# An eight-core decoder layer: softmax weights times V as one float32 product instead of float16 parts, no rotation of Q and K, x added by TensorE, and a new order

## The chip, the cores and the metric

The kernel runs on the eight cores of one Trainium2 chip. Each core takes an eighth of the batches and all the weights; the cores exchange nothing. The metric is the device time of the slowest core in microseconds (us). TensorE is called PE below, VectorE DVE, ScalarE ACT, GpSimd POOL, and SP is the queue that issues most transfers.

## The reference, cut to what matters

x is (64, 64, 128): 64 batches of 64 tokens. A core has 8 batches, 512 tokens.

```python
def _rope(x):                    # x: (batch, head, token, 8)
    H = x.shape[1]               # the position is the head's number, not the token's
    freqs = jnp.arange(H)[:, None] * inv_freq[None, :]
...
# attention, 16 heads of depth 8, on the layer-normed x
q = _rope(q)
k = _rope(k)
scores = jnp.einsum('bhtd,bhsd->bhts', q, k) / jnp.sqrt(jnp.float32(D))
attn = jax.nn.softmax(scores, axis=-1)
out = jnp.einsum('bhts,bhsd->bhtd', attn, v)
return out @ w_fc + b_fc
...
x = x + attention(_layernorm(x))
x = x + _layernorm(x) * decayed_running_sum(ctx * ctx)
# experts: h = relu(xn @ W1 + b1); logits = h @ W2 + b2; the expert with the largest logit
# gives xn @ expert_W[e] + expert_b[e]
x = x + experts(_layernorm(x))
```

Q and K of one head are turned by the same angles, since the angle depends on the head alone. A rotation of both by the same angle leaves their dot product as it was.

## The kernel before

The 512 tokens of a core are four tiles of 128 tokens (two batches each), numbered t = 0 to 3. There is no loop over them in the program's order: each engine has its own hand-written list of stage calls such as `scores(1)` or `weigh(0)`, and semaphores join the engines. An engine works its list strictly in order, so a stage that waits holds all that is listed behind it.

A tile goes through these stages. DVE takes mean and variance of x (`stats1`, `mean1`), POOL the inverse root (`root1`: an add and a power), DVE the norm (`norm1`). PE transposes it (`xT_turn`), ACT copies it out of PSUM (`xT_copy`), PE makes Q and K (`project`, L982 and L988 or L993) with weights that DVE has rotated (`rotate`, `rotated`, L403 to L411), and V (`project_v`, L1006). Q and K are split into float16 parts high and low (ACT `hi`, L774; DVE `lo`, L467), transposed together (`qkT_turn`, L1021) and copied (`qkT_copy`, L787). PE makes the scores twice: once with tokens in rows, from which DVE takes the maxima (`scores`, L1027; `maximum`, L497), and once transposed (`scores_T`, L1061). The maxima are turned and subtracted by a matmul (`mT_turn`, L1070; `mT_copy`, L795; `subtract`, L1081). ACT takes the exponential twice from the same PSUM bank, into float32 ET (`exp`, L802) and float16 EH (`high`, L811), and DVE or POOL forms EL = ET - EH (`low`, L483, L491 and L329). V is kept as two float16 parts as well (ACT L783, DVE L476). `weigh` and `weigh_low` (L1095, L1097, L1110) multiply EH with both parts of V and EL with the high part: 24 matmuls of 128x128 weights and 36 columns per tile. Both batches of a tile go through each of them, and only half of the result is used.

DVE then divides by the sums (`invert`, `divide`, L505, L514), PE transposes and projects (`attT_turn`, L1117; `project_out`, L1121, L1124), DVE adds x (`add1`, L520). The second norm's result is not formed: `gate` and `add2` fold it into the gated sum (L527, L533). The third norm (`norm3`, L538) feeds `x3T_turn` (L1129), `hidden` (L1135), `logits` (L1143, L1144) and all eight experts (`experts_a`, `experts_b`, L1153 for the bias and L1154). DVE finds the largest logit and a one-hot mask (`route`, `candidates`, `foremost`, `one_hot`), and the wanted expert is picked by multiply-adds on DVE (L572) and, for four of the eight, by scaled copies on ACT (L836) with sums on POOL (L353, L355). `add3` (L606) forms the output tile.

Zero matmuls that nobody reads (`keep_warm`, L922, 256 columns each) stand between the stages of PE: 16 and 3 at the start and groups of three later, 61 in all. `ps_q`, `ps_k`, `ps_s`, `ps_e`, `ps_c` and `ps_d` are PSUM banks; `ps_s` and `ps_e` are two banks each.

## Time and profile before

| | |
|---|---|
| median of 3 runs | 59.65 us (59.61 to 59.71) |
| the profiled execution | 59.88 us |
| its span on the slowest core (core 1) | 58.1 us |
| spans of the eight cores | 56.1 to 58.1 us |
| instructions | 1674 |

The span goes from the core's first instruction to its last; 1.78 us of the profiled execution lie around it. Busy time says how long an engine had work in flight. Matmuls overlap, so a PE that is busy all the time may still not be at its peak; the start of one group to the start of the next says better what a group costs. All rows further down are of core 1, where nothing else is said.

### The profile page before, as it was taken

To read this page: it belongs to the slowest core of one execution; us is meant where nothing else is said; L and a number is where in the kernel's file an instruction comes from. 1 tells how busy PE (TensorE), PEld (TensorE's weight loads), DVE (VectorE), ACT (ScalarE), POOL (GpSimd) and SP (SyncE) were. 2 spreads that over 40 slices of the span, in tenths; PEclk is the share of its full clock that TensorE was granted. 3 is DMA by queue.
4 is the path that set the end of the run, shared out by engine and by line. 5 is a ranking of instruction groups with operands and counts; after the bars stand their busy time and mean duration, and the time that the engine had idled before them with its cause. 6 is when DMAs were issued, how large, how long until landed. Compare 5 with 4: busy or idle time off the path is not lost.

```text
span 58.1 us, 1674 instructions; the slowest of 8 cores (56.1 to 58.1 us)
## 1 busy us (share of the span) xinstructions
PE 47.5 (82%) x617; PEld 32.7 (56%) x617; DVE 39.4 (68%) x139; ACT 28.1 (48%) x77; POOL 35.0 (60%) x77
## 2 busy tenths in 40 slices
PE   2994449999999999989989899899599986998000
PEld 1772238665776877767776576657284524445000
DVE  1034994440089294689856999896998788899940
ACT  1620132336149699949988645960143704940000
POOL 6949729998988940986098994107542384483000
PEclk9999975555899999999999999999999999999975
DMA  0363761002910000000000000000000000001102
GB/s 0 121 200 110 176 121 16 22 2 48 291 34 0 0 0 11 0 0 0 17 6 6 0 0 11 0 0 0 0 0 11 0 0 0 0 0 45 45 25 65
DMA packets 4014, 2.01 MB, mean 35 GB/s; under 512 B 768, under 2 KB 4006, under 8 KB 4006
## 3 DMA queue, kind: packets, MB, share of 16 engines
q1 hardware_dynamic: 3862, 1.71, 11.6%
q10 hardware_dynamic: 144, 0.20, 1.0%
q8 instruction: 5, 0.08, 0.6%
q14 instruction: 3, 0.02, 0.2%
HBM read 1.64 MB, written 0.26 MB: 33 GB/s over the span
## 4 chain that ended last, share of the span: by engine, by line
PE 32%; DVE 29%; ACT 13%; POOL 9%; issue 7%; DMA 5%; POOLq 0%; DVEq 0%; ACTq 0%
DMA X<-in_x_dram 5%; DVE mine L572 5%; POOL rstd L346 4%; PE ps_d L922 4%; ACT ET L802 3%; ACT EH L811 3%; DVE st L445 3%; POOL EL L329 3%; PE ps_d L958 3%; PE ps_k L1021 2%; PE ps_q L1006 2%; DVE O L606 2%; ACT parts L774 2%; DVE xn L538 2%; POOL ve L343 2%
## 5 line engine op out<-in xcount | busy, mean ns | idle before, releaser
L343 POOL TENSOR_TENSOR ve<-mv,eps_sb 128x1 f32<-128x1 f32 x12 | 3.2, 270 | 9.2 <-DVE mv L451 9.2
L922 PE MATMUL ps_d<-still 128*128 128x256 f16 x37 | 7.7, 364 | 1.1 <-DVE still L430 1.1
L346 POOL TENSOR_TENSOR rstd<-ve,half 128x1 f32<-128x1 f32 x12 | 6.7, 562 | 0.9
L329 POOL TENSOR_TENSOR EL<-ET,EH 128x512 f16<-128x512 f32 x3 | 3.9, 1295 | 4.0 <-ACT ET L802 2.2
L922 PEld LDWEIGHTS ps_d<-still 128*128 128x128 f16 x37 | 4.3, 128 | 2.5 <-DVE still L430 1.1
L497 DVE TENSOR_REDUCE mx<-ps_s 128x8 f32<-128x512 f32 x8 | 5.3, 684 | 0.1
L802 ACT ACTIVATE ET<-ps_e 128x512 f32<-128x512 f32 x8 | 4.9, 612 | 0.7 <-PE ps_e L1081 0.6
L811 ACT ACTIVATE EH<-ps_e 128x512 f16<-128x512 f32 x8 | 4.7, 605 | 0.3 <-PE ps_e L1081 0.3
L787 ACT COPY qkT<-ps_k 128x1024 f16<-128x1024 f16 x4 | 4.0, 1005 | 1.1 <-PE ps_k L1021 0.9
L1154 PE MATMUL ps_s<-ew_sb,x3T 128*128 128x512 f32 x8 | 4.1, 592 | 0.0
L467 DVE TENSOR_TENSOR parts<-ps_q,parts 128x256 f16<-128x256 f32 x4 | 1.6, 409 | 3.6 <-ACT parts L774 3.6
L476 DVE TENSOR_TENSOR V<-ps_q,V 64x128 f16<-64x128 f32 x8 | 2.4, 300 | 2.3 <-ACT V L783 2.1
L1061 PE MATMUL ps_e<-qkT 32*64 32x64 f16 x128 | 3.5, 194 | 0.0
L1061 PEld LDWEIGHTS ps_e<-qkT 32*64 32x64 f16 x128 | 2.6, 107 | 1.2 <-issue 0.6
L774 ACT CAST parts<-ps_q 128x256 f16<-128x256 f32 x4 | 1.5, 372 | 3.5 <-PE ps_q L988 3.5
L783 ACT CAST V<-ps_q 64x128 f16<-64x128 f32 x8 | 2.3, 284 | 1.8 <-PE ps_q L1006 1.7
L353 POOL TENSOR_TENSOR pairs<-late 128x256 f32<-128x256 f32 x3 | 2.2, 722 | 1.6 <-ACT late L836 1.4
L467 DVE TENSOR_TENSOR parts<-ps_k,parts 128x256 f16<-128x256 f32 x4 | 1.7, 420 | 2.1 <-ACT parts L774 2.1
L1081 PE MATMUL ps_e<-mT,shift_sb 128*128 128x128 f16 x32 | 3.1, 219 | 0.0
L1027 PE MATMUL ps_s<-qkT 32*64 32x64 f16 x128 | 3.0, 196 | 0.1
L483 DVE TENSOR_TENSOR EL<-ET,EH 128x512 f16<-128x512 f32 x4 | 2.9, 736 | 0.0
L1021 PE MATMUL ps_k<-id,parts 128*128 128x128 f16 x32 | 2.9, 243 | 0.0
(155 smaller groups left out, 136.5 us busy)
## 6 DMA issues: line engine op xcount, KB each, us to landing
ew_sb<-in_L_ffn_expert_W_dram SPq DMA_DIRECT2D x1, 512.0 KB, 5.0
X<-in_x_dram SPq DMA_DIRECT2D x4, 64.0 KB, 3.0
C<-in_ctx_dram SPq DMA_DIRECT2D x1, 256.0 KB, 4.4
out_dram<-O SPq DMA_DIRECT2D x4, 64.0 KB, 1.6
early_sb<-in_early_dram ACTq DMA_DIRECT2D x1, 192.0 KB, 3.1
w_sb<-in_L_attn_w_qkv_dram SPq DMA_DIRECT2D x1, 128.0 KB, 3.0
late_sb<-in_late_dram SPq DMA_DIRECT2D x1, 68.0 KB, 3.8
w_sb<-in_L_attn_w_qkv_dram SPq DMA_DIRECT2D x1, 64.0 KB, 3.3
```

Source lines behind the costliest of these rows:

```text
L329: g.tensor_tensor(EL[:, t, jj, :, :], ET[:, t, jj, :, :], EH[:, t, jj, :, :], ALU.subtract).then_inc(S[f"low{jj}"], 1)
L343: g.tensor_tensor(ve[:, n - 1, t, :], mv[:, n - 1, t, 1:2], eps_sb[:, :], ALU.add).then_inc(S[f"ve{n}"], 1)
L346: g.tensor_tensor(rstd[:, n - 1, t, :], ve[:, n - 1, t, :], half[:, :], ALU.pow).then_inc(S[f"rstd{n}"], 1)
L467: v.tensor_tensor(mine[:, :, lo_slots, :], src, mine[:, :, hi_slots, :], ALU.subtract).then_inc(S[f"lo_{name}"], 1)
L497: v.tensor_reduce(mx[:, t, jj, :], ps_s[jj][:, :].rearrange("p (h s) -> p h s", s=T), AX_X, ALU.max).then_inc(S[f"mx{jj}"], 1)
L787: sc.copy(qkT[:, t, :, :, :].rearrange("p q g t -> p (q g t)"), ps_k16).then_inc(S["qkT"], 1)
L802: sc.activation(ET[:, t, jj, :, :].rearrange("p g t -> p (g t)"), ps_e[jj][:, :], ACT.Exp, scale=SCALE).then_inc(S[f"exp{jj}"], 1)
L811: sc.activation(EH[:, t, jj, :, :].rearrange("p g t -> p (g t)"), ps_e[jj][:, :], ACT.Exp, scale=SCALE).then_inc(S[f"high{jj}"], 1)
L922: mm(ps[:, 0:WARM_COLS], still[:, 0:P], still[:, :], start=True, stop=True)
L1021: last = nc.tensor.transpose(ps_k16[:, at:at + P], src, id16[:, :])
L1061: last = mm(ps_e[jj][T * h2:T * h2 + T, at:at + T], qkT[rows, t, 1, g, tok], qkT[rows, t, 0, g, tok], start=(g == 0 and b == 0), stop=Fals ...
L1154: return mm(y, x3T[:, t, :], ew_sb[:, es, :].rearrange("p e n -> p (e n)"), start=False, stop=True)
```

## The change

- The rotation of the weights and biases of Q and K is gone, with its table (the transfer for `ident` is 64 KB instead of 192 KB). `project` uses `w_sb` and `b_sb` as they come. Its bias is a float32 matmul for all four tiles; it was a bfloat16 one for tiles 2 and 3.
- `weigh` multiplies float32 ET with float32 V, per batch: 16 products per tile with 64 columns of weights (the tokens of one batch) and 18 columns. EH, EL and the low part of V are gone. `project_v` makes V as 64x128 blocks with a zero for the other head, instead of 64x64.
- Q and K are transposed and copied apart (`turn`, `qT_copy`, `kT_copy`); the copy for K of tile 0 is on DVE.
- x is added by a float32 matmul with the identity in `project_out`. `stats2` reads PSUM, and ACT copies x1 out.
- `norm1` of tiles 1 to 3 is on POOL. Nine clears move from POOL to the head of DVE's list, ahead of `stats1(0)`.
- Experts are four products of 256 columns per tile instead of two of 512, with their biases listed apart. For tiles 0 and 1 DVE makes one product of 512 columns with the mask, and POOL sums; for tiles 2 and 3 DVE chains four multiply-adds; for tile 3 PE sums the four late experts.
- Zero matmuls: 28 ahead of `xT_turn(0)`, 6 more before the first scores, none between the stages after that, 8 at the very end; 42 in all.
- All five lists are in a new order.

```diff
-VCOL = 2 * 2 * FCOL
+VCOL = 2 * FCOL
...
-WARM_START = 16
-WARM_RUN = 3
+WARM_START = 26
...
+            def norm1(t):
+                pool.wait_ge(S["rstd1"], t + 1)
+                g.tensor_scalar(xn1[:, t, :], X[:, t, :], mv[:, 0, t, 0:1], rstd[:, 0, t, :], ALU.subtract,
+                                ALU.mult).then_inc(S["xn1_pool"], 1)
...
-            def rotate(qk):
...
-                signed = sin.rearrange("p (m e) -> p m e", e=2)
-                v.tensor_tensor(w_cos[:, cols], w_sb[:, cols], cos, ALU.mult).then_inc(S["w_parts"], 1)
-                for e in range(2):
-                    v.tensor_tensor(turned[:, :, e], swap[:, :, 1 - e], signed[:, :, e], ALU.mult).then_inc(S["w_parts"], 1)
...
-            def v_low(t):
-                for h2, name in ((0, "vl_up"), (1, "vl_down")):
-                    dve.wait_ge(S["v_down"], t + 1)
-                    src, (v_hi, v_lo) = v_views(h2, t)
-                    v.tensor_tensor(v_lo, src, v_hi, ALU.subtract).then_inc(S[name], 1)
-            def low(jj):
-                def stage(t):
-                    dve.wait_ge(S[f"exp{jj}"], t + 1)
-                    dve.wait_ge(S[f"high{jj}"], t + 1)
-                    v.tensor_tensor(EL[:, t, jj, :, :], ET[:, t, jj, :, :], EH[:, t, jj, :, :],
-                                    ALU.subtract).then_inc(S[f"low{jj}"], 1)
-                return stage
...
+            def kT_copy(t):
+                dve.wait_ge(S["kT_ps"], t + 1)
+                v.tensor_copy(qkT[:, t, 1, :, :].rearrange("p g t -> p (g t)"), ps_kT).then_inc(S["kT_dve"], 1)
...
-                for b, name in enumerate(("att_a", "att_b")):
-                    rows = slice(T * b, T * b + T)
-                    got = ps_c[rows, 0:PAIRS * VCOL].rearrange("p (g b h f) -> p b g h f", b=2, h=2, f=FCOL)[:, b]
-                    over = rec[rows, t, :].rearrange("p (g h) -> p g h", h=2)
-                    v.tensor_tensor(att[rows, t, :].rearrange("p (g h f) -> p g h f", h=2, f=DEPTH),
-                                    got[:, :, :, 0:DEPTH], over.unsqueeze(3).to_broadcast([T, PAIRS, 2, DEPTH]),
-                                    ALU.mult).then_inc(S[name], 1)
-            def add1(t):
-                dve.wait_ge(S["fc_ps"], t + 1)
-                v.tensor_tensor(x1[:, t, :], ps_c[:, 0:P], X[:, t, :], ALU.add).then_inc(S["x1"], 1)
+                got = ps_c[:, 0:HEADS * FCOL].rearrange("p (c f) -> p c f", f=FCOL)
+                v.tensor_tensor(att[:, t, :].rearrange("p (c d) -> p c d", d=DEPTH), got[:, :, 0:DEPTH],
+                                rec[:, t, :].unsqueeze(2).to_broadcast([P, HEADS, DEPTH]), ALU.mult).then_inc(S["att"], 1)
...
+            def product(t):
+                dve.wait_ge(S["mask"], t + 1)
+                dve.wait_ge(S["ya_ps"], 2 * t + 2)
+                y = ps_y[t][0][:, :].rearrange("p (e n) -> p e n", n=P)
+                v.tensor_tensor(mine[:, t, 0:4, :], y, mask[:, t, 0:4].unsqueeze(2).to_broadcast([P, HALF_EXPERTS, P]),
+                                ALU.mult).then_inc(S["mine"], 1)
...
             def v_copy(t):
-                if t == 0:
-                    act.wait_ge(S["v_ones"], 2)
                 act.wait_ge(S["v_ps"], t + 1)
-                for h2, name in ((0, "v_up"), (1, "v_down")):
-                    src, (v_hi, _) = v_views(h2, t)
-                    sc.copy(v_hi, src).then_inc(S[name], 1)
-            def qkT_copy(t):
-                act.wait_ge(S["qkT_ps"], t + 1)
-                sc.copy(qkT[:, t, :, :, :].rearrange("p q g t -> p (q g t)"), ps_k16).then_inc(S["qkT"], 1)
...
+            def qT_copy(t):
+                act.wait_ge(S["qT_ps"], t + 1)
+                sc.copy(qkT[:, t, 0, :, :].rearrange("p g t -> p (g t)"), ps_qT).then_inc(S["qT"], 1)
...
-            def high(jj):
-                def stage(t):
-                    if t in (0, 2, 3):
-                        act.wait_ge(S[f"e_ps{jj}"], t + 1)
-                    sc.activation(EH[:, t, jj, :, :].rearrange("p g t -> p (g t)"), ps_e[jj][:, :], ACT.Exp,
-                                  scale=SCALE).then_inc(S[f"high{jj}"], 1)
                 return stage
...
+            def x1_copy(t):
+                act.wait_ge(S["fc_ps"], t + 1)
+                act.wait_ge(S["st2"], t + 1)
+                sc.copy(x1[:, t, :], ps_c[:, 2 * P:3 * P]).then_inc(S["x1"], 1)
...
+            def warm(ps, run):
+                for _ in range(run):
+                    mm(ps[:, 0:WARM_COLS], still[:, 0:P], still[:, :], start=True, stop=True)
+            def idle(ps, name, count, run):
+                pe.wait_ge(S[name], count)
+                warm(ps, run)
...
+                        pe.wait_ge(S["one"], 1)
+                        pe.wait_ge(b_in, 16)
...
-                        if t == 0:
-                            pe.wait_ge(S["one"], 1)
-                            pe.wait_ge(S[("bq_rot", "bk_rot")[qk]], 1)
-                        last = mm(ps, one_row[:, :], b_rot[:, cols], start=False, stop=True)
-                    else:
-                        if t == 2:
-                            pe.wait_ge(S["ones"], 1)
-                            pe.wait_ge(S["b_rows"], 1)
-                        last = mm(ps, ones_rows[:, :], b_rows[:, cols], start=False, stop=True)
...
             def project_v(t):
-                if t == 0:
-                    pe.wait_ge(S["w_v"], 2)
-                if t <= 1:
-                    pe.wait_ge(S["lo_q"], t + 1)
+                pe.wait_ge(S["w_v"], 2)
+                pe.wait_ge(S["xT"], t + 1)
+                if t:
+                    pe.wait_ge(S["mT1"], t)
                 for b in range(2):
                     for h2 in range(2):
-                        at = 2 * P + T * b
-                        last = mm(ps_q[T * h2:T * h2 + T, at:at + T], xT[:, t, T * b:T * b + T], w_v[:, h2, :],
+                        at = P * b
+                        last = mm(ps_s[1][T * h2:T * h2 + T, at:at + P], xT[:, t, T * b:T * b + T], w_v[:, h2, :],
                                   start=True, stop=True)
...
-            def weigh(t):
...
+            def weigh(jj):
+                def stage(t):
+                    pe.wait_ge(S["v_high"], t + 1)
+                    pe.wait_ge(S[f"exp{jj}"], t + 1)
+                    if t == 0:
+                        pe.wait_ge(S["v_ones"], 2)
+                        pe.wait_ge(S["b_out"], 1)
+                    else:
+                        pe.wait_ge(S["x1"], t)
                     for g in range(QUADS):
-                        cols = slice(VCOL * (HALVES * g + jj), VCOL * (HALVES * g + jj) + VCOL)
-                        mm(ps_c[:, cols], EH[:, t, jj, g, :], V[:, t, 0, cols], start=(jj == 0 and g == 0), stop=False,
-                           skip_group_check=True)
-                        mm(ps_c[:, cols], EH[:, t, jj, g, :], V[:, t, 1, cols], start=False, stop=False,
-                           skip_group_check=True)
-            def weigh_low(t):
-                for jj in range(HALVES):
-                    if jj and t == tiles - 1:
-                        if t == 3:
-                            pe.wait_ge(S["low_last"], 1)
-                    else:
-                        pe.wait_ge(S[f"low{jj}"], t + 1)
-                    for g in range(QUADS):
-                        cols = slice(VCOL * (HALVES * g + jj), VCOL * (HALVES * g + jj) + VCOL)
-                        last = mm(ps_c[:, cols], EL[:, t, jj, g, :], V[:, t, 0, cols], start=False, stop=True,
-                                  skip_group_check=True)
-                last.then_inc(S["pv_ps"], 1)
+                        pair = HALVES * g + jj
+                        for b in range(2):
+                            tok = slice(T * b, T * b + T)
+                            last = mm(ps_c[tok, VCOL * pair:VCOL * pair + VCOL], ET[:, t, jj, g, tok],
+                                      V[:, t, b, VCOL * pair:VCOL * pair + VCOL], start=True, stop=True)
+                    if jj:
+                        last.then_inc(S["pv_ps"], 1)
+                return stage
...
+                pe.wait_ge(fc_in, 48)
+                pe.wait_ge(S["o_rows"], 1)
+                mm(ps_c[:, 2 * P:3 * P], attT[:, t, :], wfc[:, :], start=True, stop=False)
+                mm(ps_c[:, 2 * P:3 * P], ident, X[:, t, :], start=False, stop=False)
+                mm(ps_c[:, 2 * P:3 * P], ones_rows[:, :], o_rows[:, :], start=False, stop=True).then_inc(S["fc_ps"], 1)
...
+            def sum_late(i):
+                def stage(t):
+                    pe.wait_ge(S["late"], HALF_EXPERTS * t + i + 1)
+                    pe.wait_ge(S["x1"], tiles)
+                    last = mm(ps_c[:, 0:P], ident, mine[:, t, HALF_EXPERTS + i, :], start=i == 0,
+                              stop=i == HALF_EXPERTS - 1)
+                    if i == HALF_EXPERTS - 1:
+                        last.then_inc(S["late_ps"], 1)
+                return stage
```

PE's list at its start. `L922` of before and `L862` of after are zero matmuls; `L1006` and `L911` make V; `L1027` and `L929` are the scores, `L958` and `L873` the decayed sum over the context. Before:

```order
L922 MATMUL ps_d<-still 128x256 x19
L971 MATMUL ps_q<-early_sb,xn 128x128
L922 MATMUL ps_c<-still 128x256 x3
...
L1006 MATMUL ps_q<-w_v,xT 64x64 x4
L922 MATMUL ps_d<-still 128x256 x3
L1021 MATMUL ps_k<-id,parts 128x128 x8
L962 MATMUL ps_c<-wfc,bv_sb 3x128
L971 MATMUL ps_q<-early_sb,xn 128x128
L958 MATMUL ps_d<-kv,late_sb 128x512
```

After:

```order
L862 MATMUL ps_d<-still 128x256 x28
L886 MATMUL ps_q<-ident,xn 128x128
...
L911 MATMUL ps_s<-w_v,xT 64x128 x4
L922 MATMUL ps_q<-id,parts 128x128 x4
L862 MATMUL ps_d<-still 128x256
L922 MATMUL ps_k<-id,parts 128x128 x4
L862 MATMUL ps_d<-still 128x256 x3
L886 MATMUL ps_q<-ident,xn 128x128
L862 MATMUL ps_d<-still 128x256 x2
L929 MATMUL ps_s<-qkT 64x64 x16
L969 MATMUL ps_e<-qkT 64x64 x16
```

The decayed sum and the projections of tile 1 stood ahead of the first scores; now they stand behind them.

ACT's list from the first exponentials on. `L811` is EH, `L802` and `L739` are ET, `L783` and `L717` copy V, `L787`, `L722` and `L726` the transposed Q and K, `L761` and `L699` the decayed sum. Before:

```order
L811 ACTIVATE EH<-ps_e 128x512
L761 COPY rs<-ps_d 128x512
L802 ACTIVATE ET<-ps_e 128x512
L811 ACTIVATE EH<-ps_e 128x512
L802 ACTIVATE ET<-ps_e 128x512
L783 CAST V<-ps_q 64x2x8x8 x2
L795 ACTIVATE mT<-ps_s 8x128
L787 COPY qkT<-ps_k 128x1024
```

After:

```order
L699 COPY rs<-ps_d 128x512
L733 ACTIVATE mT<-ps_s 8x128 x2
L712 CAST parts<-ps_k 128x32x8
L712 CAST parts<-ps_q 128x16x16
L739 ACTIVATE ET<-ps_e 128x512 x2
L717 COPY V<-ps_s 128x32x8
L722 COPY qkT<-ps_q 128x512
L726 COPY qkT<-ps_k 128x512
L703 COPY xT<-ps_q 128x128
```

Four exponentials per tile became two; the rest of the list moved up around them.

DVE's list at its end. `L606` and `L574` form the output, `L547` and `L526` take the largest logit, `L563` and `L543` make the mask, `L571`, `L572` and `L561` pick the expert. Before:

```order
L547 TENSOR_REDUCE top<-ps_e 128x1
L606 TENSOR_TENSOR O<-mine 128x128
L553 SCALAR_TENSOR_TENSOR pick<-ps_e,top,late_sb 128x8
L606 TENSOR_TENSOR O<-mine 128x128
L559 TENSOR_REDUCE top<-pick 128x1
L563 TENSOR_SCALAR mask<-pick,top 128x8
L572 SCALAR_TENSOR_TENSOR mine<-ps_s,mask,x 128x128
L571 TENSOR_SCALAR mine<-ps_s,mask 128x128
L572 SCALAR_TENSOR_TENSOR mine<-ps_s,mask,mine 128x128 x6
L606 TENSOR_TENSOR O<-mine 128x128 x2
```

After:

```order
L526 TENSOR_REDUCE top<-ps_d 128x1
L533 SCALAR_TENSOR_TENSOR pick<-ps_d,top,late_sb 128x8
L539 TENSOR_REDUCE top<-pick 128x1
L543 TENSOR_SCALAR mask<-pick,top 128x8
L561 SCALAR_TENSOR_TENSOR mine<-ps_s,mask,x 128x128
L561 SCALAR_TENSOR_TENSOR mine<-ps_s,mask,mine 128x128 x2
L574 TENSOR_TENSOR O<-folded,mine 128x128
L561 SCALAR_TENSOR_TENSOR mine<-ps_s,mask,mine 128x128
L574 TENSOR_TENSOR O<-ps_c,mine 128x128
```

The eight picks of the last tile became four, and the output of tiles 0 and 1 left the list for POOL's.

## Rows read from the trace of the kernel before

**Rows 1.** Spans and granted clock of three cores.

```profile
core 1: 58.1 us, clock 0.922
core 3: 56.7 us, clock 0.968
core 6: 56.1 us, clock 0.983
```

**Rows 2.** Stretches of core 1: length, busy of each engine, clock, DMA.

```profile
5.00:10.00 5.00, 2.70 (x15) 2.05 (x15) 4.19 (x19) 0.96 (x5) 3.54 (x12) 0.81 0.52 115
10.00:15.00 5.00, 5.00 (x27) 2.85 (x26) 1.28 (x4) 2.10 (x5) 4.74 (x11) 0.51 0.20 47
20.00:25.00 5.00, 4.85 (x119) 3.76 (x118) 3.36 (x8) 4.89 (x13) 2.74 (x5) 1.00 0.01 3
```

**Rows 3.** The chain that ended last, first 33 us: start, length, what.

```profile
8.45 0.21 DVE w_rot L411
8.71 0.80 PE ps_k L982 x2
11.95 0.85 PE ps_k L1021 x8
13.72 1.53 PE ps_d L958 x2
15.25 0.22 PE ps_q L982 x2
15.47 0.23 PE ps_q L988 x2
16.14 0.27 PE ps_s L1027 x16
16.85 0.38 PE ps_q L1006 x8
17.23 0.55 PE ps_k L1021 x8
18.11 0.37 PE ps_e L1061 x16
28.94 1.60 POOL EL L329
```

**Rows 4.** The timeline: start, length, engine, line, out<-in, count.

```profile
1.06 4.01 PE L922 MATMUL ps_d<-still 128*128 128x256 f16 x19 [1.06 <-DVE still L430]
5.21 0.45 DVE L456 TENSOR_SCALAR xn<-X,mv,rstd 128x128 f32<-128x128 f32 x1 [1.04 <-POOL rstd L346]
5.94 0.49 PE L922 MATMUL ps_c<-still 128*128 128x256 f16 x3
22.34 0.45 PE L1006 MATMUL ps_q<-w_v,xT 128*64 128x64 f32 x8
39.77 0.37 PE L1110 MATMUL ps_c<-V,EL 128*128 128x36 f16 x8
```

**Rows 5.** Groups by line and shape: busy, mean ns, idle before.

```profile
L811 ACT ACTIVATE EH<-ps_e 128x512 f16<-128x512 f32 x8 | 4.7, 605 | 0.3 <-PE ps_e L1081 0.3
L836 ACT ACTIVATE late<-ps_k,mask 128x128 f32<-128x128 f32 x8 | 2.3, 375 | 0.0
```

**Rows 6.** The same chain, from the attention of tile 3 on.

```profile
41.97 0.30 PE ps_c L1117
48.40 0.30 PE ps_e L1129
48.70 0.22 PE ps_k L1153
48.91 0.86 PE ps_k L1154 x2
53.02 0.24 DVE mask L563
55.56 0.29 DVE O L606
```

More of the change, by code:

```diff
@@ L147, in decoder_layer @@
         mask = sb("mask", [P, tiles, EXPERTS])
[L148 to L150 removed]
+        mine = sb("mine", [P, tiles, EXPERTS, P])
+        folded = sb("folded", [P, tiles, HALF_EXPERTS, P])
         O = sb("O", [P, tiles, P])
@@ L563, in one_hot @@
                 v.tensor_scalar(mask[:, t, :], pick[:, t, :], top[:, t, 1:2], None, ALU.is_equal).then_inc(S["mask"], 1)
-            def expert(t, e):
-                half, i = divmod(e, HALF_EXPERTS)
-                y = ps_y[t][half][:, P * i:P * i + P]
-                to, mark = mine[:, t, half, :], mask[:, t, e:e + 1]
-                if half and not i:
-                    return v.tensor_scalar(to, y, mark, None, ALU.mult)
-                return v.scalar_tensor_tensor(out=to, in0=y, scalar=mark, in1=to if i else x2[:, t, :], op0=ALU.mult, op1=ALU.add)
@@ L625, in _ @@
+            select0, select1, select2, select3 = (select(i) for i in range(HALF_EXPERTS))
+            still_zero(0)
+            clear(0)
+            clear_eb(0)
+            v_sums(0)
+            v_ones(0)
+            v_ones(1)
             stats1(0)
@@ new lines, in _ @@
+            mT_turn0, mT_turn1 = mT_turn(0), mT_turn(1)
+            subtract0, subtract1 = subtract(0), subtract(1)
+            weigh0, weigh1 = weigh(0), weigh(1)
+            sum_late0, sum_late1, sum_late2, sum_late3 = (sum_late(i) for i in range(HALF_EXPERTS))
+            expert_bias0, expert_bias1 = expert_bias(0), expert_bias(1)
+            experts0, experts1, experts2, experts3 = (experts(n) for n in range(4))
+            pe.wait_ge(S["still"], 1)
+            warm(ps_d, WARM_START)
```

980 lines of the change are left out of this document (468 added, 512 removed).

## The prediction

> **What bounds the kernel now.** I read the cores first, then the stretches of core 1, then the chain that ended last, and went to the timeline for single starts. The cores show that the same program takes 56.1 us where the granted clock stays high to the end (0.983), 56.7 at 0.968 and 58.1 at 0.922 [rows 1]: a low stretch of the clock costs up to 2.0 us, and the slowest core counts. The stretches place it on core 1: the clock is 0.81 from 5 to 10 us, where PE is busy 2.70 of 5.00 us, and 0.51 from 10 to 15 us, which is the lower of its two levels, 1.2 GHz, nearly throughout; from 20 us on it is 1.00, 2.4 GHz [rows 2].
>
> The chain falls into three pieces.
> - Head, to the first scores at 16.14 us. The normed x is ready at 5.21 + 0.45 = 5.66 [rows 4], but K's projection starts at 8.71, as soon as its rotated weights are there (8.45 + 0.21) [rows 3]. Then it runs on PE at half clock: transposes 0.85, which take 0.55 later, and the decayed sum 1.53, all ahead of the scores [rows 3].
> - Middle, from there to the last product with V: tile 3's closes at 39.77 + 0.37 = 40.14 [rows 4]. No single engine binds. From 20 to 25 us PE is busy 4.85 and ACT 4.89 of 5.00 us [rows 2]; later the chain waits 1.60 us for one EL on POOL [rows 3].
> - Tail: attention of tile 3 transposed at 41.97, its third norm transposed at 48.40, output at 55.56 + 0.29 = 55.85 [rows 6]. To the span's end at 58.1 is 2.25 us, the last transfer out.
>
> **The head after.** Without rotation, K's and Q's projections wait only for the transposed x. Two things stand against that. DVE now clears nine areas ahead of `stats1(0)`; no row of DVE clears that much, so I bound it by 0 (it is done before x lands) and 0.6, and take 0.3. And 28 zero matmuls stand ahead of `xT_turn(0)` instead of 19. The 19 take 4.01 us, 0.21 each; the three at 5.94 take 0.49, of which the last one's own 0.27 leaves 0.11 of spacing [rows 4]. Nine more cost 9 x 0.11 = 1.0 or 9 x 0.21 = 1.9, so PE is free at 5.07 + 1.0 = 6.1 or at 7.0, while x is ready at 5.66 + 0.3 = 6.0. I take 6.3.
>
> **PE's own work after**, per tile at full clock, start to start: transposing x 0.25 (a guess between 0.11 and 0.3); Q and K 2 x (0.22 + 0.23) = 0.9; transposes 0.55; scores 0.7, in two halves of which the row shows one as 0.27; scores transposed 2 x 0.37; two turns of the maxima 0.3; subtraction 0.45, a little under the transposes, which have its shape; output projection with x 0.5, two float32 products at the projections' 0.22 and a small bfloat16 one; its transpose 0.14 [rows 3].
> - V: 8 float32 instructions on 64 columns take 0.38 start to start with what follows, and of 0.45 in flight the last one's own latency is some 0.22, so their own spacing is about 0.03 [rows 3, 4]. With 128 columns I double the spacing and keep the rest: 0.6. If the two halves of the array don't overlap it is 8 x 0.11 = 0.9.
> - Weights times V: 16 float32 products are 32 instructions, as every float32 product in the rows is two [rows 3]. The nearest row is V's own, of the same 64-column weights in alternating halves: 0.03 each, 1.05 with the changes of shape. Its whole row divided by eight, 0.38 / 8 = 0.0475, gives 1.5. Before, 24 float16 instructions cost 24 x (0.37 / 8) = 1.1 at most by the row of the last eight [rows 4], and some 0.6 if the last one's latency of about 0.18 is taken off it. So this step costs PE 0 to 0.9 us per tile more, 0.45 as taken.
>
> Together 0.25 + 0.9 + 0.55 + 0.7 + 0.74 + 0.3 + 0.45 + 0.5 + 0.14 + 0.6 + 1.05 = 6.2 us per tile, 24.7 for four. Once: decayed sum 0.86 (the same shape as an expert product [rows 6]), bias through the output projection 0.2, six zero matmuls 0.7. Of the experts, three products of 256 columns (0.43 each), four biases (0.22 each) and 0.4 of small ones are listed ahead of the last `weigh`: 2.5 [rows 6]. Sum 29.0 us.
>
> The skill has a rule against this. *The Trainium skill, "TensorE: Matmul & The Clock Gate", sections "LDWEIGHTS (loading the stationary operand)" and "Weight-path perf modes — Fast Weight Load (FWL) and DoubleRow", says that a weight load takes its columns over 1.2 ns, and that the fast load is off for float32 and for fewer than 128 weights. By that estimate 32 loads of 64 columns cost 32 x 53 ns = 1.7 us per tile, 0.65 more than taken, which would put the sum 2.6 us higher.* The trace has 8 such loads with their products inside 0.38 us, 0.0475 each at most [rows 3], less than that rule gives; the mechanism, a product bound by its weight load, is the first rival below.
>
> **The other engines after.** ACT loses eight EH of 0.605 alone, some 0.5 in a row, and gets four copies of x1, and in the tail four more late experts of 0.375 [rows 5]: about 0.8 us per tile less in the middle, out of the 4.89 in 5.00 [rows 2]. DVE loses five EL, V's low part, the rotation, x's addition and half of the divisions and picks. POOL's EL of 1.60 is gone from between exponential and product. So PE with 6.2 us per tile is what remains late, and its 27 zero matmuls (27 x 0.11 = 3.0 us) that stood between stages pay for the dearer products. What PE still waits for: tile 0's hops through ACT and DVE up to its first scores, which I put at 10 us; the context's square on POOL, now behind three norms; the copies of Q and K and the exponentials of tiles 1 and 2. I sum short waits of 0.2 to 0.5 us there to 1.8. Then the last `weigh` closes at 6.3 + 29.0 + 1.8 = 37.1, against 40.14: 3.0 us earlier. The head's 6 us are not all gained, since the middle was ACT's and becomes PE's.
>
> **The tail after.** 40.14 to 41.97 was 1.83 us, as DVE was busy with other tiles; division in one instruction directly behind makes it 0.75: -1.1. From there to the transposed third norm I expect no gain (6.4 us): a hop through DVE's addition is gone, but project_out(3) is listed behind two transposes that need tile 0's pick, and POOL's sums stand ahead of the last root. From the transposed norm to the mask (53.02 + 0.24 - 48.40 = 4.86 [rows 6]) experts come in pieces of 0.43 instead of pairs of 0.86, and no output of other tiles stands between on DVE: 3.6, so -1.2. Picks: four in a chain with ACT and PE beside them take as long as eight did in two chains: 0. So -2.3.
>
> **Sum.** 59.88 - 3.0 - 2.3 = 54.6 for the profiled kind of execution, 54.4 against the median, which is 0.23 lower. That takes the clock as high throughout, worth up to 2.0 us more in the head of before [rows 1]; part of that is in the 3.0 already. PE is now fuller between 6 and 10 us than the 2.70 of 5.00 that went ahead of the fall [rows 2], so it may stay up, but on eight cores one low stretch is enough; I add 0.3: **54.7 us**.
>
> **Rivals.**
> - *Weight loads bind PE.* 1.5 instead of 1.05 per tile for the weighing and 0.9 instead of 0.6 for V: 0.75 x 4 = 3.0 us, nearly all of it on the path since PE has no zero matmuls left to give: 57.5. For it: both are new shapes. Against: V's row. Chance 0.16.
> - *The clock falls as on core 1.* Two low stretches while tile 0 and 1 pass: 2.0 us less the 0.3 counted, 56.4. For: the head is made of short PE pieces with hops between. Chance 0.14.
> - *PE's waits hide each other and the tail gains at the third norm too*: 1.2 less waits and 1.2 less tail, 52.4. For: DVE and POOL have more room. Chance 0.12.
> - *Slower.* Each float32 instruction of the weighing takes what a full 128x128 one does, 0.11 (0.22 for two [rows 3]), because a switch between halves of the array empties it: 32 x 0.11 = 3.5 instead of 1.05 per tile, +9.8 over four, 64 us. It decides from 0.03 + 5.0 / 128 = 0.07 per instruction on, where the gain is used up. V's row, which switches in the same way, speaks against it. Chance 0.03.
> - *It does nothing*, gains given back in the middle by ACT, which keeps some 4.2 us per tile and now has Q's and K's copies apart in its list. Chance 0.01.
>
> The forecast itself has 0.54. Its own range is 53.2 to 56.0; with the rivals 52.3 to 57.6. A difference under 0.2% can't be told from none here. Faster by more than that: 0.54 + 0.16 + 0.14 + 0.12 = 0.96, less a little for the rivals' own spread, 0.95; within: 0.01; slower: 0.04.
>
> **What would show it.** First scores near 10 us and at clock 1.00 from 6 us on; weigh's 16 instructions of half a tile in about 0.5 us; the last weigh closed near 37; from there to the output 13.4 us instead of 15.7; PE's work in the middle without zero matmuls still near full, ACT well under. I am wrong if weigh's spacing is over 0.05, if the clock is low beyond 10 us, or if PE stands idle over 3 us in the middle.

## The result, and the profile after

The changed kernel took **53.54 us, median of 4 executions (53.40 to 54.37)**; the kernel before took 59.67 beside it (59.61 to 59.71). The ratio is 0.8965, 95% interval 0.8939 to 0.8992. Every ratio here compares undisturbed executions alone (in others the cores of a die ran at a lower clock), so it can differ from the quotient of the medians. Forecast were 54.7 us, with an own range of 53.2 to 56.0. The time lies in that range, but 1.2 us under the number, and the parts of the sum are further off than the sum.

Three cores of the profiled execution (53.62 us). Each row is core, span, granted clock:

```profile
core 0: 51.8 us, clock 1.000
core 2: 51.6 us, clock 1.000
core 5: 51.6 us, clock 0.992
```

Against [rows 1] the eight cores stand within 0.2 us of each other, where they stood 2.0 us apart, and none shows a low clock. From here on it is core 0, one of the two slowest. Three stretches of it (window, length, busy time of PE, PEld, DVE, ACT and POOL with instructions, clock, DMA):

```profile
6.40:10.18 3.78, 3.42 (x32) 2.38 (x31) 2.23 (x7) 2.35 (x8) 3.49 (x8) 1.00 0.52 101
10.18:35.40 25.22, 24.27 (x536) 20.03 (x535) 14.49 (x41) 14.54 (x43) 12.91 (x28) 1.00 0.10 25
35.40:49.87 14.47, 12.55 (x73) 9.24 (x72) 11.67 (x38) 6.53 (x24) 8.50 (x15) 1.00 0.03 9
```

The cuts are those of the prediction: first scores, last product with V closed, output written. In the middle PE is busy 24.27 of 25.22 us, ACT 14.54. In [rows 2] ACT had 4.89 of 5.00 us beside PE's 4.85: of the two, PE alone is full now.

The chain that ended last (start, length, what), of which these pieces answer to [rows 3] and [rows 6]:

```profile
10.41 0.80 POOL xn L321
11.21 1.02 POOL kv L301
12.27 1.13 PE ps_d L873 x2
...
14.95 0.59 PE ps_s L911 x8
...
16.12 1.04 PE ps_c L1007 x32
...
17.43 0.27 PE ps_s L929 x15
17.70 0.21 PE ps_e L969 x13
...
17.96 0.17 PE ps_s L929 x13
18.13 0.25 PE ps_e L969 x15
18.38 0.26 PE ps_c L1015
...
34.33 1.07 PE ps_c L1007 x32
...
39.28 1.28 DVE x L514
...
41.45 0.67 POOL folded L337
42.12 0.52 POOL rstd L315
42.66 0.48 DVE xn L519
43.19 0.33 PE ps_d L1033
...
47.30 0.24 DVE mask L543
...
49.58 0.29 DVE O L574
```

The first three rows are a piece of the chain that the prediction had only among its short waits: POOL norms tiles 1 to 3, then multiplies the context, and only then can PE take the decayed sum. `L911` is V, in 0.59; `L1007` is a tile's weighing, 32 instructions in 1.04. From 17.43 to 18.38 both kinds of scores of a tile (`L929`, and `L969` transposed) pass in 0.95, the one kind listed between the halves of the other. The last weighing closes at 34.33 + 1.07 = 35.40, and the output is written at 49.58 + 0.29 = 49.87.

Two pairs of rows of the timeline, each a POOL row and the DVE row beside it, hold what went wrong in the tail (start, length, engine, line, operation, shapes):

```profile
39.16 1.26 POOL L328 TENSOR_TENSOR folded<-mine 128x512 f32<-128x512 f32 x1
39.28 1.28 DVE L514 SCALAR_TENSOR_TENSOR x<-gated,rstd,x 128x128 f32<-128x128 f32 x1 [0.51 <-POOL rstd L315]
...
43.54 1.26 POOL L328 TENSOR_TENSOR folded<-mine 128x512 f32<-128x512 f32 x1
43.77 1.06 DVE L543 TENSOR_SCALAR mask<-pick,top 128x8 f32<-128x8 f32 x1
```

`L514` takes 0.35 for the other three tiles and `L543` 0.23 for the other three; the slow `L543` is tile 2's mask, which stands on DVE ahead of tile 3's. Here each ends just behind POOL's sum of 512 columns: 39.16 + 1.26 = 40.42 and 39.28 + 1.28 = 40.56; 44.80 and 44.83.

### The profile page after: what moved, and what is told of

It reads as the page before. It is cut to its first block, busy times and chain, and to the rows that moved or that the text cites. A ratio compares the mean times of both kernels' runs of the same rounds, so it can differ in the third digit from the quotient of the medians.

```text
span 51.8 us, 1809 instructions; the slowest of 8 cores (51.6 to 51.8 us)
## 1 busy us (share of the span) xinstructions
PE 45.6 (88%) x666; PEld 35.5 (69%) x666; DVE 32.2 (62%) x105; ACT 25.0 (48%) x76; POOL 26.5 (51%) x60
## 4 chain that ended last, share of the span: by engine, by line
PE 38%; DVE 20%; POOL 14%; issue 7%; DMA 7%; SPq 4%; ACT 4%; DVEq 1%; POOLq 0%
DMA X<-in_x_dram 7%; PE ps_c L1007 6%; POOL rstd L315 5%; POOL xn L321 4%; DVE x L514 3%; DVE mine L561 3%; PE ps_k L1077 3%; PE ps_e L988 3%; DVE mx L487 2%; PE ps_s L911 2%; PE ps_c L1085 2%; PE ps_d L873 2%; PE ps_s L929 2%; POOL kv L301 2%; PE ps_e L969 2%
## 5 line engine op out<-in xcount | busy, mean ns | idle before, releaser
L862 PE MATMUL ps_d<-still 128*128 128x256 f16 x42 | 8.0, 345 | 1.2 <-DVE still L409 1.0
L862 PEld LDWEIGHTS ps_d<-still 128*128 128x128 f16 x42 | 5.0, 125 | 3.0 <-DVE still L409 1.0
L1007 PEld LDWEIGHTS ps_c<-V,ET 128*64 128x64 f32 x128 | 4.1, 137 | 1.1 <-issue 0.8
L739 ACT ACTIVATE ET<-ps_e 128x512 f32<-128x512 f32 x8 | 4.7, 612 | 0.2 <-PE ps_e L988 0.2
L1007 PE MATMUL ps_c<-V,ET 128*64 128x18 f32 x128 | 4.6, 213 | 0.0
L1077 PE MATMUL ps_s<-ew_sb,x3T 128*128 128x256 f32 x16 | 4.4, 388 | 0.0
L770 ACT ACTIVATE mine<-ps_s,mask 128x128 f32<-128x128 f32 x8 | 2.3, 370 | 3.4 <-DVE mask L543 3.4
L745 ACT COPY attT<-ps_c 128x128 f32<-128x128 f32 x4 | 1.1, 268 | 5.1 <-PE ps_c L1015 5.1
L929 PE MATMUL ps_s<-qkT 32*64 32x64 f16 x128 | 3.5, 195 | 0.0
L969 PE MATMUL ps_e<-qkT 32*64 32x64 f16 x128 | 3.3, 192 | 0.0
L770 ACT ACTIVATE mine<-ps_k,mask 128x128 f32<-128x128 f32 x8 | 2.8, 377 | 1.0 <-DVE mask L543 1.0
L514 DVE SCALAR_TENSOR_TENSOR x<-gated,rstd,x 128x128 f32<-128x128 f32 x4 | 2.3, 584 | 1.5 <-POOL rstd L315 1.5
L733 ACT ACTIVATE mT<-ps_s 8x128 f16<-8x128 f32 x8 | 1.9, 262 | 2.1 <-PE ps_s L978 2.0
L1077 PEld LDWEIGHTS ps_s<-ew_sb,x3T 128*128 128x128 f32 x16 | 2.7, 191 | 0.2
L969 PEld LDWEIGHTS ps_e<-qkT 32*64 32x64 f16 x128 | 2.8, 107 | 0.0
L929 PEld LDWEIGHTS ps_s<-qkT 32*64 32x64 f16 x128 | 2.4, 105 | 0.4 <-issue 0.2
```

What stands on the lines that cost most here:

```text
L514: v.scalar_tensor_tensor(out=x2[:, t, :], in0=gated[:, t, :], scalar=rstd[:, 1, t, :], in1=x1[:, t, :], op0=ALU.mult, op1=ALU.add).then_in ...
L739: sc.activation(ET[:, t, jj, :, :].rearrange("p g t -> p (g t)"), ps_e[jj][:, :], ACT.Exp, scale=SCALE).then_inc(S[f"exp{jj}"], 1)
L770: sc.activation(mine[:, t, e, :], ps_y[t][1][:, P * i:P * i + P], ACT.Copy, scale=mask[:, t, e:e + 1]).then_inc(S["late"], 1)
L862: mm(ps[:, 0:WARM_COLS], still[:, 0:P], still[:, :], start=True, stop=True)
L929: return mm(ps[tok, at:at + T], qkT[rows, t, 0, g, tok], qkT[rows, t, 1, g, tok], stop=False, skip_group_check=True, **how)
L969: last = mm(ps_e[jj][T * h2:T * h2 + T, at:at + T], qkT[rows, t, 1, g, tok], qkT[rows, t, 0, g, tok], start=(g == 0 and b == 0), stop=Fals ...
```

## The experiments

Spans by core and the granted clock are those of each run's profiled execution. Where cores of one run differ in clock, cores at 1.000 are compared with the 51.6 us of the changed kernel. Ratios are against the kernel before on the same chip.

**1. Is PE's work on the path? (e1_weigh_twice)** Each product with V is issued twice.

```diff
-                    for g in range(QUADS):
+                    for g in [g for g in range(QUADS) for _ in range(2)]:
```

> The changed kernel, with each half of the weighing issued twice over (the second pass writes the same result), so PE gets another 32 instructions per tile, 1.04 us by the chain's row of the changed kernel. Theory A, PE alone binds the middle: nearly all of 4 x 1.04 = 4.2 us is on the path, 53.5 + 3.4 to 4.2 = 57 to 57.7. Theory B, other engines bind the middle and PE has room: under 1.5 us more, below 55.

59.14 us (58.87 to 60.43), ratio 0.993 (0.9894 to 0.9966). Cores at clock 1.000 span 55.6 to 56.1 us, those at 0.97 span 57.0 to 57.1. Tile 3's weighing on core 4:

```profile
37.08 2.05 PE L1007 MATMUL ps_c<-V,ET 128*64 128x18 f32 x64
```

It was 1.11 in flight for 32. So the second 32 cost 0.94 a tile, 3.8 over four, and the span grows by 4.0 to 4.5 where the clock stayed at 1.000: what PE is given more in the middle is paid in full, as theory A has it. The time is above A's 57.7, since four cores ran at 0.97 and end some 1 us later still. Together this spends nearly the whole gain, so the price of the product was indeed the point on which the sign hung.

**2. Has ACT room? (e2_exp_twice)** EH's exponential is put back ahead of each ET, its result unused.

```diff
+        EH = sb("EH", [P, tiles, HALVES, QUADS, P], F16)
+                    sc.activation(EH[:, t, jj, :, :].rearrange("p g t -> p (g t)"), ps_e[jj][:, :], ACT.Exp,
+                                  scale=SCALE)
```

> The changed kernel, with ACT taking each exponential a second time into a float16 tile that nobody reads, as before: eight more activations at about 0.5 us in a row. Theory A, PE binds and ACT has room for about 0.8 us per tile: 0.5 to 2 us more, 54 to 55.5. Theory B, ACT binds the middle of the changed kernel still: all 4 us show, 57.5.

57.83 us (56.51 to 58.62); no interval. Cores at clock 1.000 span 54.6 to 54.7 us: 3.0 more, for 8 x 0.5 = 4 us of ACT. A stretch of core 4's chain:

```profile
21.64 0.49 ACT qkT L723
22.13 0.50 ACT EH L740
22.63 0.49 ACT ET L742
23.12 0.48 ACT qkT L727
23.60 0.28 ACT V L718
23.88 0.50 ACT EH L740
24.38 0.50 ACT ET L742
```

Neither theory's number: 3.0 lies between A's 2 and B's 4. The prediction had this wrong: that ACT has room by its busy share does not mean that ACT's instructions are off the path. The exponential comes before the product, and what is put between them is paid at three quarters of its price. PE's busy time from 10 to 35 us fell from 23.77 to 22.21 on core 4, so PE waits for ACT there. In the new order, leaving out the second exponential is thus a real part of the gain, beside the zero matmuls that PE lost.

**3. What do the zero matmuls cost? (e3_zeros_back)** 27 of them, by three, ahead of nine stages of the middle.

```diff
+            def zeros(_):
+                pe.wait_ge(S["rs"], 1)
+                warm(ps_d, 3)
+            zeros(0)
             turn_q(1)
...
+            zeros(0)
             weigh0(0)
```

> The changed kernel, with 27 zero matmuls put back between the stages of tiles 0 to 2, in nine groups of three. Theory A, PE binds: 27 x 0.11 = 3.0 us less what falls into waits, 2.2 to 3.0 us more, 55.7 to 56.5. Theory B, they fall into idle time as zero matmuls are meant to: under 0.8 us more.

56.47 us (56.35 to 56.62), ratio 0.948 (0.9427 to 0.9534); cores 54.3 to 54.5, +2.8. 27 x 0.11 = 3.0: they count nearly in full, as the prediction had it. Between first scores and the last product with V, however, the kernel before had only 21 of them (seven groups of three); the other six stood in its head.

**4. What does the rotation cost? (e4_rotation_back)** The ten rotation steps on DVE, the sine and cosine columns in the first transfer, and the waits of the projections are put back.

```diff
-                        pe.wait_ge(w_in, 16)
+                        pe.wait_ge(S["w_rot"], qk + 1)
                         pe.wait_ge(S["one"], 1)
-                        pe.wait_ge(b_in, 16)
+                        pe.wait_ge(S["b_rot"], qk + 1)
...
             norm1(0)
+            rotate(0)
+            rotate_bias(0)
+            rotated(0)
+            rotated_bias(0)
```

> The changed kernel, with weights and biases of Q and K rotated again on DVE ahead of the second tile's statistics, and the whole table loaded. Theory A, the head of the path was the rotation: K's projection waits about 3 us longer and the following tiles' norms too, so 2.5 to 3.5 us more, 56 to 57, and up to 2 more if the clock falls in the longer gap. Theory B, the head is hidden because the decayed sum waits for the context anyway: under 1 us more.

57.66 us (57.65 to 57.71), ratio 0.968 (0.9618 to 0.9742). Four cores span 54.2 (+2.6) at clock 0.993 to 1.000, the other four 55.7 to 55.9 at 0.966 to 0.969. So the rotation costs 2.6 us, and on some cores 1.5 to 1.7 more. The 2.6 do not come by K's projection: first scores move from 9.86 (core 4 of the changed kernel) to 11.68 (core 2 here), 1.8. By the rows they come by DVE's statistics, which feed POOL: its product of the context, behind three norms, ends at 13.60 + 1.04 = 14.64 instead of 10.93 + 1.04 = 11.97, 2.7 later, and PE stands idle for it for 1.74 us. Where the clock falls it does so behind this idle stretch (0.73 from 15 to 20 us on core 3), but all eight cores have that stretch and four keep 1.00. What parts them is not shown.

**5. The float32 product alone (e5_before_f32).** In the kernel before: V's and the exponentials' low parts go, the weighing takes 32 float32 instructions, the order stays.

```diff
-VCOL = 2 * 2 * FCOL
+VCOL = 2 * FCOL
-        V = sb("V", [P, tiles, 2, PAIRS * VCOL], F16)
+        V = sb("V", [P, tiles, 2, PAIRS * VCOL])
-            high0(0)
-            low0(0)
-            weigh_low(0)
...
```

> The kernel before, in its old order and with its rotation and zero matmuls, with this part alone changed: weights and V in float32, 16 products of 64 columns of weights and 18 columns per tile; EH, EL and the low part of V gone, V made by one ACT copy. Theory A, the splits on ACT, DVE and POOL bound the middle together with PE: 1.5 to 3 us less, 56.7 to 58.2. Theory B, the part pays only with the new order, as PE's dearer products eat it: 59.2 to 60.

59.87 us (59.49 to 59.94), ratio 1.0191 (1.0087 to 1.0296). The part that names the change gives nothing by itself, and by the interval costs 1 to 3%. Its price is as in the changed kernel (the 128 instructions of `L1071` mean 213 ns in flight, as those of `L1007`). From first scores to the last product with V closed it is 24.62 us on core 3 (15.76 to 39.27 + 1.11), where it was 24.07 before (16.07 to 40.14): 0.55 more. PE was busy 4.96 and 4.96 of 5.00 us from 15 to 25 us there, where zero matmuls still stood; what DVE, ACT and POOL were spared lay beside a PE that had no room. A part of the cost is not the product's: cores 1 and 3 end at 57.6 and 57.7, the others at 56.0 to 56.9, and on core 3 K's projection takes 0.80 and V 1.12 at a recorded clock of 1.00, which run 11 takes up.

**6. The clock of before (e6_before_fuller_head).** The kernel before with 21 more zero matmuls in its head, where PE waited.

```diff
-WARM_START = 16
+WARM_START = 23
+            for _ in range(8):
+                mm(ps_d[:, 0:WARM_COLS], still[:, 0:P], still[:, :], start=True, stop=True)
             project_q(0)
+            for _ in range(6):
+                mm(ps_d[:, 0:WARM_COLS], still[:, 0:P], still[:, :], start=True, stop=True)
```

> The kernel before, with 21 more zero matmuls between its start and K's first projection, mostly where PE stood idle. Theory A, part of the gain of the change is the clock: granted clock near 1.00 on all cores and 1.2 to 2 us less, 57.7 to 58.5. Theory B, the clock falls all the same or its fall cost nothing that counts: 59.4 to 60.

58.40 us (58.15 to 59.10) against 59.59, ratio 0.9935 (0.9886 to 0.9983); the clock is 0.980 to 1.000, where [rows 1] have 0.922 to 0.983. The medians lie 1.2 us apart, which is theory A's number; by the interval of the ratio 0.1 to 0.7 us of the whole gain is the clock alone.

**7. Are the 28 zero matmuls at the start needed? (e7_fewer_zeros)**

```diff
-WARM_START = 26
+WARM_START = 17
```

> The changed kernel, with 19 zero matmuls at the start instead of 28. Theory A, the clock stays up because the head itself is fuller: 53.2 to 53.6, clock 1.00. Theory B, it is the nine more zero matmuls that hold it up: clock 0.92 to 0.97 on some cores and 1 to 2 us more.

54.25 us (54.17 to 55.45), ratio 0.9249 (0.9205 to 0.9293). Seven cores end at 51.6 to 51.7 as before, core 5 at 52.4 with first scores at 11.54. The recorded clock is 1.00 everywhere. Neither theory's number. The nine zeros cost nothing, and without them one core's head comes 1.7 us later than the 9.86 of four others (in two other executions three and five cores end at 52.2 to 52.4). How little of a late head reaches the end is taken up in run 10, why it is late in run 11.

**8. Two moves at once (e8_both_moved).** The decayed sum goes behind tile 1's projections (PE and ACT), and POOL's sums over tile 0's experts behind tile 3's last root. Run 9 and run 10 do one each.

> The changed kernel, with two moves: PE's decayed sum and ACT's copy of it stand behind the transposes of tile 1 instead of ahead of the first maxima, and POOL's two sums of tile 0 stand behind the last root instead of around it. By the rows of the changed kernel the first takes a wait of 0.8 us and 1.1 us of product off tile 0's path, of which the product comes back later on PE: 0.8 less. The second takes 0.9 us (an addition on DVE that took 1.28 beside POOL's sum) and up to 0.7 of queue off the tail. Theory A, both are on the path: 51.3 to 52.2. Theory B, the waits only move: 53.2 to 53.7.

53.55 us (53.20 to 53.71), ratio 0.9125 (0.9044 to 0.9207). The median is theory B's, but four cores end at 50.8 to 50.9, 0.7 less than the 51.6; the others at 51.1 to 51.9, with first scores as late as 10.90.

**9. Only POOL's sums moved (e9_folds_later).**

```diff
-            fold4(0)
             widen3(3)
-            fold2(0)
             root3(3)
+            fold4(0)
+            fold2(0)
             fold1(0)
```

> Only POOL's list changes: the first two sums over tile 0's experts stand behind the root of tile 3's third norm instead of ahead of it. Theory A (the tail lost its gain because DVE's last gated addition runs in 1.28 us beside POOL's sum of 512 columns instead of 0.35, and the root waits for a sum of 0.72): that addition takes 0.35 again, the mask of tile 3 is ready 1.4 us after the same start earlier than now (45.9 instead of 47.5), and the cores end at 50.8 to 51.1 instead of 51.6 to 51.8, since POOL's sums are then what is last. Rival B (the addition is slow for a reason of its own, such as PSUM read beside PE): it stays at 1.28, and the span at 51.6.

53.05 us (52.86 to 53.36), ratio 0.8966 (0.8886 to 0.9046); all eight cores end at 51.0 to 51.1, 0.6 less. Core 4:

```profile
39.02 0.35 DVE L514 SCALAR_TENSOR_TENSOR x<-gated,rstd,x 128x128 f32<-128x128 f32 x1 [0.51 <-POOL rstd L315]
...
40.85 1.27 POOL L328 TENSOR_TENSOR folded<-mine 128x512 f32<-128x512 f32 x1
...
41.39 0.81 DVE L519 TENSOR_SCALAR xn<-x,mv,rstd 128x128 f32<-128x128 f32 x1
...
42.26 0.33 PE L1033 MATMUL ps_d<-ident,xn 128*128 128x128 f32 x1 [0.16 <-DVE xn L519]
...
45.29 0.72 POOL L337 TENSOR_TENSOR folded<-folded 128x256 f32<-128x256 f32 x1
...
45.54 0.51 DVE L543 TENSOR_SCALAR mask<-pick,top 128x8 f32<-128x8 f32 x1
...
48.16 0.29 DVE L574 TENSOR_TENSOR O<-folded,mine 128x128 f32<-128x128 f32 x1 [0.76 <-POOL folded L341]
```

The addition `L514` is back at 0.35, with nothing changed but what POOL does beside it: theory A holds. Now it is `L519` that ends with POOL's sum (40.85 + 1.27 = 42.12 and 41.39 + 0.81 = 42.20), so the transposed norm comes 0.7 earlier than on core 4 of the changed kernel (42.94), not 0.9. Tile 2's mask (42.83) takes 0.23 again as well. Tile 3's is now the one beside a sum of POOL, takes 0.51 and is ready at 46.05 (forecast 45.9). By its spans this is the best version that was run, 0.6 ahead of the changed kernel; the ratios against the kernel before, 0.8966 and 0.8965, do not tell the two apart.

**10. Only the decayed sum moved (e10_sum_later).**

```diff
             bias_v(0)
-            decay_sum(0)
             mT_turn0(0)
...
             turn_k(1)
+            decay_sum(0)
             weigh0(0)
```

> Only the decayed sum over the context and its copy to SBUF are moved, from ahead of tile 0's maxima behind the projections of tile 1 (PE and ACT). Theory A (the 0.81 us that PE stands idle for POOL's product of the context near 11.2 us is made up by tile 1's work and costs the end nothing, as PE's backlog is what counts): 51.6 to 51.8, no change. Rival B (the idle time is lost at the end): the last product with V closes 0.8 us earlier and the cores end at 50.8 to 51.0.

54.11 us (53.96 to 54.23), ratio 0.9126 (0.906 to 0.9192); cores 51.4 to 52.3, all at clock 1.000. First scores and last weighing, first on cores 4 and 5 of the changed kernel:

```profile
9.86 0.34 PE L929 MATMUL ps_s<-qkT 32*64 32x64 f16 x16
...
34.00 1.11 PE L1007 MATMUL ps_c<-V,ET 128*64 128x18 f32 x32
...
10.67 0.34 PE L929 MATMUL ps_s<-qkT 32*64 32x64 f16 x16
...
34.00 1.11 PE L1007 MATMUL ps_c<-V,ET 128*64 128x18 f32 x32
```

Then on cores 1 and 2 of this run:

```profile
9.86 0.34 PE L929 MATMUL ps_s<-qkT 32*64 32x64 f16 x16
...
33.84 1.11 PE L1007 MATMUL ps_c<-V,ET 128*64 128x18 f32 x32
...
10.73 0.34 PE L929 MATMUL ps_s<-qkT 32*64 32x64 f16 x16
...
34.73 1.11 PE L1007 MATMUL ps_c<-V,ET 128*64 128x18 f32 x32
```

In the changed kernel first scores may come at 9.86 or at 10.67, the last weighing starts at 34.00 either way: PE waits for POOL's product of the context, and 0.8 us of PE's head are free. On each of the eight cores the last weighing starts 22.0 us behind the start of the decayed sum, whatever its first scores (core 0: 12.27 and 34.26, core 4: 12.02 and 34.00). So what stands behind the decayed sum takes PE the same time everywhere, and its start is set by POOL's three norms and its product; on run 4's cores at clock 1.000 the distance is nearly the same (14.70 to 36.63 on core 1), so its 2.6 us are theirs. With the sum moved a start at 9.86 gains only 0.16, since tile 1's work has its own waits, and each later start is paid in full (24.0 us from first scores to last weighing on both cores). Theory A's reason holds, that PE's backlog is what counts then; its number doesn't: the move costs the slowest core 0.5 us.

**11. Both moves, 19 zero matmuls (e11_moved_fewer).** The edits of runs 7, 9 and 10 together.

> Both moves together, with 19 zero matmuls at the start instead of 28. Theory A (the four cores of the run with both moves that ended at 51.7 to 51.9 were late only because the 28 zero matmuls ran till 6.9 to 7.1 us at the lower clock rate, the others till 5.7): with 19 no zero matmul ends later than x is normed, first scores stand near 9.87 on every core, all cores end at 50.8 to 51.0, and the median is 52.8. Rival B (the clock comes up later for want of work at the start): the granted clock is below 0.99 and some cores end at 51.7 or later.

54.32 us (54.13 to 54.37), ratio 0.9157 (0.9106 to 0.9209). Five cores end at 50.8 to 51.0, three at 52.1 to 52.5, and these three are the ones whose clock over the whole span is below 0.99 (0.962, 0.985, 0.987): rival B's signs. A's reason is refuted, since the zero matmuls ended at 5.28 on core 0 and 5.27 on core 3. Two products on core 0, then on core 3:

```profile
6.64 0.49 PE L898 MATMUL ps_q<-w_sb,xT 128*128 128x128 f32 x2 [0.36 <-ACT xT L703]
...
7.73 0.66 PE L911 MATMUL ps_s<-w_v,xT 128*64 128x128 f32 x8
...
6.68 0.80 PE L898 MATMUL ps_q<-w_sb,xT 128*128 128x128 f32 x2 [0.35 <-ACT xT L703]
...
8.69 1.12 PE L911 MATMUL ps_s<-w_v,xT 128*64 128x128 f32 x8
```

Same start, other speed: 0.80 is what this product took in [rows 3], where the clock was 0.81. So core 3 comes out of the same zero matmuls with a slower PE, though its recorded clock is 1.00 from 5 to 12 us. Core 5 does the same; on core 2 the record shows the fall (0.71 from 6.6 to 8 us, 0.50 from 8 to 10). With 19 zeros a slow PE at a recorded 1.00 stood in the head of one core in run 7 and of two here, first scores as late as 11.54 and 11.52; with 28 the latest were at 10.67 in the changed kernel. So the nine zeros do buy something.

**12. The last steps reordered (e12_end_order).** As run 11, and:

```diff
-            add_pool(1)
             fold1(2)
+            add_pool(1)
...
-            add3(2)
             select3(3)
+            add3(2)
             add3(3)
```

> As the run before, and the last steps in another order: POOL ends tile 2's sum of experts before tile 1's output addition, and DVE takes tile 3's last pick before it waits for that sum. With both moves the last output addition stood at 48.60 on core 2, of which 0.77 us was DVE waiting for POOL with the last pick behind it. Theory A (the end is then set by that wait): the last addition starts 0.4 us earlier, cores end at 50.4 to 50.6, median 52.4. Rival B (the end is set by the sum of the late experts on PE and ACT, which stands beside it): 50.8, no change.

54.45 us (53.05 to 55.37), no interval: four cores had the late head again, so only the others are compared. On core 4 the last output is written at 48.07 + 0.28 = 48.35, 0.5 earlier than in run 11 (48.56 + 0.29 = 48.85), as A has it, yet the core ends at 50.9 against 50.8. Outputs leave by one queue in the order of the tiles (start of the first issue, time to the end of the last), here and in run 11:

```profile
43.83 5.50 SPq L224 DMA_DIRECT2D out_dram<-O  x4
```

```profile
43.82 5.38 SPq L224 DMA_DIRECT2D out_dram<-O  x4
```

The last issue ends at 49.33 here, 49.20 there. Tile 1's addition is now POOL's last, at 48.00, and the issues of tiles 1, 2 and 3, some 0.4 each, stand one behind another from there. Rival B's number came, but by these rows for a third reason, which no run isolates.

## Why the prediction was right, and where it was not

Measured on core 0, in the order of the prediction's steps.

- **Head.** PE free at 1.04 + 5.35 = 6.39 (taken 6.3), first scores at 10.18 (10). Right on this core; that it hits is luck in part, since the 28 zero matmuls end between 5.60 and 6.88 on the eight cores. That each us of the head moves the end was wrong: 0.8 us of PE's head is free, by run 10, as POOL's norms and product come later.
- **V and the weighing.** 0.59 (0.6) and 1.04 (1.05), from the spacing in V's row. The rival of weight loads that bind PE and the slower case both fell with it. 32 instructions with their loads in 1.04 us are 0.033 each, less than *the Trainium skill, "TensorE: Matmul & The Clock Gate", section "LDWEIGHTS (loading the stationary operand)"*, gives for 64 columns (53 ns); by the measurement this shape of alternating halves is cheaper than the rule, as the prediction took from V's row.
- **PE's sum, the step that failed.** Behind tile 0's scores were to follow 29.0 - 0.25 - 0.9 - 0.55 - 0.6 - 0.7 = 26.0 us of PE; they are 24.27. Wrong was the term of the scores, 0.7 + 0.74 per tile. It is what they cost in the kernel before, start to start, but it holds a wait of the old order. There the second halves stand right behind the first ones, for which they have to wait; between the 16.14 and the 16.85 of [rows 3] the chain has

```profile
16.41 0.04 issue
16.45 0.40 PE ps_s L1027 x15
```

so that the first half takes 0.27 with its last one's latency, which nothing covers. The new list has `scores_T` between the halves, and the two kinds run into one another: 0.95 for both (17.43 to 18.38) in place of 1.44, and 0.90 to 1.10 on the four tiles. That is 1.9 us too much over four, a little more than the whole miss. The order is part of the change; the prediction priced its stages by the order of before. Rows show this, no run puts the old order of the scores back.
- **Waits.** The prediction has 1.8 us, of them 10 - 6.3 - 3.0 = 0.7 in the head and 1.1 behind it; measured are 25.22 - 24.27 = 0.95 behind it, 0.8 of it POOL's product of the context. Right in size. Not as right in kind: POOL's product was one short wait among others, and it sets the end of the middle (run 10); and run 2 shows that ACT, busy 14.54 of 25.22 us, has room for only 1 us more.
- **Last weighing closed:** 35.40 (37.1), 4.7 us earlier than before instead of 3.0.
- **Tail.** 15.71 became 14.47 (13.4 forecast): -1.2 instead of -2.3. Attention: 36.08 - 35.40 = 0.68 (0.75), right. From there to the transposed third norm 43.19 - 36.08 = 7.11 (6.4), wrong by 0.7. To the mask 47.54 - 43.19 = 4.35 (3.6), wrong by 0.75. Picks 2.33 (2.6), better by 0.3.
- **The cause of both tail misses** is POOL beside DVE. "POOL's sums stand ahead of the last root" was seen as a queue, not as something that stretches DVE's own instructions. Run 9 shows the first: without the sum beside it `L514` takes 0.35 and the norm comes 0.7 earlier. The second is tile 2's mask, 1.06 beside a sum of 512 columns. In run 9 it takes 0.23, tile 3's 0.51 beside a sum of 256, and the stretch is 46.05 - 42.26 = 3.8; as everything behind moved too, this one is less clean than the first.
- **Clock.** +0.3 was taken, nothing was lost: 1.00 on the slowest core, with 2.0 us between cores gone. The rival of a falling clock did not come, though runs 1, 2, 4 and 11 show how near it is.
- **The end.** 1.93 from output to span's end (2.25 before), 53.62 - 51.8 = 1.8 outside it, as before.

Together: 1.7 too much in the middle, 1.1 too little in the tail, 0.3 for the clock and 0.3 at the end. The total is nearer than its parts because the tail's miss cancels most of the middle's; that much of it is luck.

What the runs don't settle: how the 6.1 us divide between the parts. Rotation (2.6, and 1.5 to 1.7 more on cores where the clock falls), zero matmuls (2.8) and the second exponential (3.0), each put back alone, add up to more than the gain, and the float32 product alone gives nothing in the old order. So they share one path. That the product's worth lies in what it lets go is argued, not shown: the changed order with float16 parts was not run. Nor were x's addition on PE, the first norms on POOL or the experts' smaller pieces put back one by one.

## What to carry to other kernels

When a part is removed, ask what the engine that is late next still carries: the product in float32 gave nothing while zero matmuls still filled PE. Price pipelined instructions by the start of one group to the start of the next, and then ask what of that price is a wait that the new order fills. Judge what sets the end by a distance that stays the same on all cores, as the 22.0 us here, and not by busy shares. Before a sum goes to POOL beside the chain's DVE steps, look at what DVE does in that time, and put it behind the last root that waits.
